# Second attention's context: two sums earlier, the last one later, and three copies on another engine

## The chip, the cores and the metric

One core of a Trainium2 chip runs the kernel as one launch. Times are device microseconds; the median of three runs of the kernel before is 765.72 us (765.58 to 767.6). The profile is of one further execution.

## The reference, cut to what matters

```python
# x: (8, 64, 64, 64) float32
x = x + _L0_conv_ref(_ln_c(x), ...)      # first attention, group norm
t = _to_tokens(x)
t = t + _L0_ffn_ref(_ln_t(t), ...)       # mixture of experts
x = _from_tokens(t, x)
x = x + _L1_conv_ref(_ln_c(x), ...)      # second attention: the change is here
t = _to_tokens(x)
t = t + _L1_ffn_ref(_ln_t(t), ...)       # batch norm, recurrence over 1024 steps

def _L1_conv_ref(x, Wk, bk, Wq, bq, Wv, bv, Wr, br, head_count):   # 8 heads
    k = relu(_conv1x1(x, Wk, bk)); q = relu(_conv1x1(x, Wq, bq)); v = _conv1x1(x, Wv, bv)
    context  = einsum('bhkn,bhvn->bhkv', k, v)        # sum over all 4096 positions
    attended = einsum('bhkv,bhkn->bhvn', context, q)
    return _conv1x1(attended, Wr, br)
```

The second attention has no softmax. Its context is a sum over all positions of an image, so the kernel makes one pass over the data that builds the context, folds the output weights `Wr` into it (one 128 x 128 matrix per pair of images), and then a second pass that multiplies that matrix with `q` and adds the result to `x`.

## The kernel before

Two images lie side by side on the 128 partitions, so there are four pairs; each has 4096 positions, worked in chunks of 512, 8 a pair and 32 in all. Each engine has its own program, a loop over slots; in a slot it does its own step for several chunks at different stages (chunk `slot + 6` is being turned while chunk `slot` is summed into the context). Engines wait for each other by semaphores alone, and each works strictly in the order written. The first and the last slots of a loop are written out, which lets work be put `ahead` of or `behind` a certain slot; the slots between run in a hardware loop.

**The context pass** (class `LinearAttention`, methods at lines 826 to 932) has slots 0 to 31 (and a lead-in). In slot s TensorE multiplies chunk s's keys with its normalised positions into a 65-column block (line 830), transposes chunk s+3 (842), makes keys of chunk s+2 (856), in odd slots queries of two chunks (865), and turns chunk s+6 (264). VectorE does the statistics of chunk s+5 (272), centres chunk s+4 (305), copies chunk s's block out of the accumulator (926) and adds the key bias to chunk s+2 (932). GpSimd scales chunk s+4 (318) and combines the statistics of chunk s+5 (281 to 292). ScalarE computes the reciprocal deviation of chunk s+4 (309, 313), applies the key relu (885), copies a transpose (891) and makes one half of a query block (898). SyncE loads chunks and moves each pair of chunks' queries home with four DMAs (818), in order behind the query blocks on ScalarE.

**The context of a pair** (class `LinearContext`) is made when its 8 blocks are there: a sum over the 8 blocks (`sums`, 969), two column copies and two diagonals out of it (`parts`, 975 and 979), a transpose by TensorE (`turn`, 987), a copy back (`turned_back`, 993), a product with the value weights (`product`, 999 and 1002), the head blocks cut out (`heads`, 1011), the product with `Wr` (`mixed`, 1020) and a copy to its place (`mix_out`, 1026). Every operation on VectorE in this class is a link of a chain: it raises one semaphore, and VectorE waits for it before it goes on. Pair 0 is made by itself (slots 24 to 27), so that the second pass can begin; pairs 1 to 3 together, from slot 31 to apply slot 0.

**The apply pass** (class `LinearApply`) has slots -3 to 31, and its steps -7 to -4 are begun behind slots 28 to 31 of the context pass. In apply slot s VectorE centres chunk s+3 (305), does the statistics of chunk s+4 (272), adds attention, bias and `x` of chunk s+6 (`scalar_tensor_tensor`, 1153) and takes the batch norm's statistics of chunk s+1 (1158). ScalarE computes the reciprocal deviation (309, 313), prepares the mix weights (1116, which wait for `mix_out` at the first chunk of pair 0 and of pair 1), and copies two results out of the accumulators (1122, 1129). TensorE multiplies with the mix weights (1076), with the weights of the recurrence (1084), transposes (1094) and turns (264). SyncE stores chunk s+6 twice, on chip (1057) and to DRAM (1058). The add of line 1153 writes one of two buffers, so it first waits until both stores of the chunk two before are done:

```python
dve.wait_ge((s.xc0, s.xc1)[two], 32 * half)
nc.vector.scalar_tensor_tensor(self.xst[two], self.zP[two][:, :], m.w("br1"), m.X[:, cols(i)], ...)
```

After the apply pass come the batch norm's factors and the recurrence, which need all of it.

## Time and profile before

| | before |
|---|---|
| median of 3 runs | 765.72 us (765.58 to 767.6) |
| profiled execution | 764.53 us, its span 762.7 us |
| TensorE matmul busy | 670.5 us (88%) |
| VectorE busy | 635.7 us (83%) |
| ScalarE busy | 477.7 us (63%) |
| GpSimd busy | 454.4 us (60%) |

The span is the time from the first to the last instruction of the trace; the profiled execution's own time is 1.83 us longer. In a timeline each row is one instruction or a run of the same instruction: start and duration in us, engine, line, operation, output and input, and, in brackets, how long the engine stood idle before it and which instruction ended that. A row may overlap the next by some tens of ns, since engines pipeline.

### The profile page before, as it was taken

What the parts mean: (1) busy time and instruction counts of PE and PEld (TensorE: products, weight loads), DVE (VectorE), ACT (ScalarE), POOL (GpSimd) and SP (SyncE); (2) the same over time, 40 slices, a digit from 0 to 9 for tenths busy, and PEclk for the clock granted to TensorE, in tenths of its full rate; (3) what the DMA queues carried; (4) which work ended last, traced back from release to release, by engine and by line L of the source; (5) the groups of instructions that cost most, each with busy time, mean ns of one, the idle gap of its engine ahead of it and who ended that gap; (6) DMA issues with size and microseconds to landing.
All of it is one profiled execution on the core that took longest, in us unless ns stands there. A gap on an engine that the chain in (4) does not pass through costs nothing. (4 is left out here: it accounts for less than half of the span.)

```text
span 762.7 us, 17402 instructions
## 1 busy us (share of the span) xinstructions
PE 670.5 (88%) x4218; PEld 388.7 (51%) x4246; DVE 635.7 (83%) x1897; ACT 477.7 (63%) x1053; POOL 454.4 (60%) x911
## 2 busy tenths in 40 slices
PE   5999999786899999999899889999997999949970
PEld 3666666333544444444434335777664555528860
DVE  4999996899688788878877878778868999959997
ACT  3666677167778777778775223666652565538970
POOL 4855565433677777777777675666624666640660
PEclk9999999999799999999999999999999999988995
DMA  5212221014354445444434311555535444410019
GB/s 188 79 60 73 70 71 34 1 52 151 103 134 115 133 121 133 127 121 120 128 110 124 83 57 56 167 167 165 165 71 193 151 181 165 178 43 1 1 79 363
DMA packets 45795, 86.44 MB, mean 113 GB/s; under 512 B 6448, under 2 KB 6576, under 8 KB 45616
## 3 DMA queue, kind: packets, MB, share of 16 engines
q1 hardware_dynamic: 45744, 85.85, 36.3%
q8 instruction: 21, 0.34, 0.2%
q14 instruction: 30, 0.25, 0.1%
HBM read 18.71 MB, written 16.78 MB: 47 GB/s over the span
## 5 line engine op out<-in xcount | busy, mean ns | idle before, releaser
L318 POOL TENSOR_TENSOR YA<-YA 128x512 f32<-128x512 f32 x96 | 100.1, 1042 | 99.6 <-DVE YA L305 67.9
L1644 DVE TENSOR_TENSOR YA<-PS,YA 128x512 f32<-128x512 f32 x192 | 125.2, 683 | 21.4 <-PE PS L1539 16.9
L272 DVE BATCH_NORM_STATS2 YA<-PS 128x6 f32<-128x64 f32 x768 | 109.7, 216 | 22.8 <-PE PS L264 10.8
L1559 PE MATMUL PS<-YA 128*64 128x512 f32 x512 | 123.8, 605 | 0.0
L1475 ACT ACTIVATE YA<-YA,small 64x256 f32 (+1 forms) x128 | 107.5, 840 | 4.7 <-DVE small L1269 1.4
L1406 POOL TENSOR_TENSOR YA<-YA 128x512 f32<-128x512 f32 x64 | 81.5, 1277 | 33.2 <-ACT YA L1465 33.2
L309 ACT ACTIVATE YA<-YA,W 128x8 f32<-128x8 f32 x96 | 28.7, 299 | 82.7 <-POOL YA L292 82.6
L264 PE MATMUL PS<-W,YA 128*128 128x128 f32 x384 | 61.9, 285 | 13.9 <-DMA YA<-x_dram 7.2
L1539 PE MATMUL PS<-YA 128*128 128x512 bf16 x171 | 62.3, 386 | 9.0 <-DVE YA L1644 3.6
L305 DVE TENSOR_TENSOR YA<-PS,YA 128x512 f32<-128x512 f32 x96 | 65.4, 681 | 5.0 <-POOL YA L286 2.4
L1465 ACT COPY YA<-PS 128x512 f32<-128x512 f32 x64 | 37.6, 587 | 50.8 <-PE PS L1559 47.5
L264 PEld LDWEIGHTS PS<-W,YA 128*128 128x128 f32 x384 | 44.9, 144 | 47.6 <-issue 36.5
L1559 PEld LDWEIGHTS PS<-YA 128*64 128x64 f32 x512 | 31.1, 135 | 53.8 <-issue 39.1
L1539 PEld LDWEIGHTS PS<-YA 128*128 128x128 bf16 x192 | 16.1, 97 | 73.0 <-DVE YA L1644 51.8
L1414 POOL TENSOR_TENSOR YA<-YA 128x512 f32<-128x512 f32 x32 | 40.8, 1274 | 20.8 <-ACT YA L1493 20.8
L1845 DVE TENSOR_SCALAR PS<-YA,small 128x256 f32 (+1 forms) x112 | 47.9, 485 | 1.6 <-ACT work L1854 0.7
L1717 DVE TENSOR_TENSOR X<-X,PS 128x512 f32 (+1 forms) x32 | 22.0, 686 | 27.5 <-PE PS L1559 26.5
L1887 POOL TENSOR_TENSOR X<-X,YA 128x256 f32<-128x256 f32 x32 | 26.1, 926 | 28.5 <-ACT YA L1854 28.5
L455 ACT ACTIVATE YA<-PS,small 128x512 f32<-128x512 f32 x32 | 22.0, 687 | 33.2 <-DVE small L527 33.2
L1213 PE MATMUL PS<-X,work 128*128 128x512 f32 x64 | 34.5, 643 | 8.4 <-DVE YA L1218 5.2
L208 PE MATMUL PS<-W,YA 128*128 128x144 f32 x256 | 38.5, 294 | 1.2 <-issue 1.0
L208 PEld LDWEIGHTS PS<-W,YA 128*128 128x128 f32 x256 | 37.4, 198 | 3.5 <-issue 2.7
(198 smaller groups left out, 1579.6 us busy)
## 6 DMA issues: line engine op xcount, KB each, us to landing
YA<-YA SPq DMA_DIRECT2D x192, 128.0 KB, 2.3
YA<-x_dram SPq DMA_DIRECT2D x64, 256.0 KB, 2.8
X<-YA SPq DMA_DIRECT2D x64, 256.0 KB, 2.4
YA<-X SPq DMA_DIRECT2D x32, 256.0 KB, 2.4
x_scratch<-YA SPq DMA_DIRECT2D x32, 256.0 KB, 2.3
out_dram<-X SPq DMA_DIRECT2D x16, 512.0 KB, 5.4
W<-wpk_dram SPq DMA_DIRECT2D x1, 1032.0 KB, 6.3
YA<-mpk_dram SPq DMA_DIRECT2D x1, 778.0 KB, 5.2
```

What stands on the lines that cost most here:

```text
L208: mm = nc.tensor.matmul(centered(P + 2 * E)[:, t, :], xst[:, t * P:(t + 1) * P], both, start=True, stop=True)
L264: mm = nc.tensor.transpose(side.tok[par][:, t * P:(t + 1) * P], xst[:, t * P:(t + 1) * P], m.w("I"))
L272: ins = nc.vector.bn_stats(side.st[par][:, 6 * g:6 * (g + 1)], side.tok[par][:, g * C:(g + 1) * C])
L305: nc.vector.tensor_tensor(views(side.xT[four]), views(side.tok[par][:, :]), mean, ALU.subtract).then_inc(s.cent, 1)
L318: nc.gpsimd.tensor_tensor(views(side.xT[four]), views(side.xT[four]), groups(side.rstd[par]), ALU.mult).then_inc(s.norm, 1)
L1406: nc.gpsimd.tensor_tensor(xg[q], xg[q], dup[four][q % 2], ALU.mult).then_inc(s.xgp, 1)
L1414: nc.gpsimd.tensor_tensor(xst[four], xst[four], xin[two], ALU.add).then_inc(s.xa, 1)
L1475: nc.scalar.activation(tst[two][odd * C:(odd + 1) * C, :].rearrange("p (r h c) -> p c r h", h=2, c=C)[:, :, :, h], Yr[q, cols(a, C), cols( ...
L1539: nc.tensor.matmul(gbD[q % 2][:, :], sel[:, q * P:(q + 1) * P], gT[two], start=True, stop=True).then_inc(s.bcd, 1)
L1559: mm = nc.tensor.matmul(moP[h * C:(h + 1) * C, :], mw("WE")[:, e * C:(e + 1) * C], xg[2 * e + h], start=False, stop=(e == E // 2 - 1), ski ...
L1644: nc.vector.tensor_tensor(xg[q], gbD[q % 2][:, :], dup[four][q % 2], ALU.mult).then_inc(s.xgd, 1)
L1845: nc.vector.tensor_scalar(as_column(bank[h][par]), column(Ws, h, j), r.ba, None, ALU.mult).then_inc(u[h], 1)
```

## The change

Pair 0: its sum and diagonals stay on VectorE behind slot 24; its two column copies go to ScalarE behind slot 25, its turned-back copy to ScalarE behind slot 26, its head blocks to VectorE behind slot 27, its copy out to ScalarE behind slot 28. TensorE's three steps for it move one slot on, to 26, 27 and 28. Pairs 1 and 2 are summed one at a time behind slots 27 and 28 (before: together behind slot 29). Pair 3 is summed behind the apply step of slot 31, where it stood ahead of it; the diagonals of pairs 1 to 3 go behind apply slot -3. Their column copies, turned-back copy and copy out go to ScalarE, behind slot 31 and apply slots -2 and 0. The one semaphore of the chain becomes one for each kind of operation, so VectorE no longer waits behind each of its own.

```diff
--- before.py
+++ after.py
@@ -726,11 +726,11 @@
         ctx, app = self.context, self.apply
 
         def ahead(s):
-            if s == NCH - 7:
+            if s == NCH - 6:
                 ctx.turn(pe, FIRST_PAIR)
-            elif s == NCH - 6:
+            elif s == NCH - 5:
                 ctx.product(pe, FIRST_PAIR)
-            elif s == NCH - 5:
+            elif s == NCH - 4:
                 ctx.mixed(pe, FIRST_PAIR)
 
         def behind(s):
@@ -747,9 +747,26 @@
         steps(pe, 8, lambda k, u: app.tensor(pe, k, u), ahead_of_apply, start=-3)
 
     def run_scalar(self, act):
-        app = self.apply
-        steps(act, 6, lambda k, u: self.scalar(act, k, u), behind=lambda s: app.begin(app.scalar, act, s), start=0)
-        steps(act, 8, lambda k, u: app.scalar(act, k, u), start=-3)
+        ctx, app = self.context, self.apply
+
+        def behind(s):
+            if s == NCH - 7:
+                ctx.columns(act, FIRST_PAIR)
+            elif s == NCH - 6:
+                ctx.turned_back(act, FIRST_PAIR)
+            elif s == NCH - 4:
+                ctx.mix_out(act, FIRST_PAIR)
+            app.begin(app.scalar, act, s)
+            if s == NCH - 1:
+                ctx.columns(act, OTHER_PAIRS)
+
+        def behind_apply(s):
+            if s == -2:
+                ctx.turned_back(act, OTHER_PAIRS)
+            elif s == 0:
+                ctx.mix_out(act, OTHER_PAIRS)
+        steps(act, 6, lambda k, u: self.scalar(act, k, u), behind=behind, start=0)
+        steps(act, 8, lambda k, u: app.scalar(act, k, u), behind=behind_apply, start=-3)
 
     def run_gpsimd(self, pool):
         app = self.apply
@@ -766,28 +783,22 @@
 
         def behind(s):
             if s == NCH - 8:
-                ctx.sums(dve, FIRST_PAIR, 1)
-                ctx.parts(dve, FIRST_PAIR)
-            elif s == NCH - 7:
-                ctx.turned_back(dve, FIRST_PAIR)
-            elif s == NCH - 6:
+                ctx.sums(dve, FIRST_PAIR)
+                ctx.diagonal(dve, FIRST_PAIR)
+            elif s == NCH - 5:
                 ctx.heads(dve, FIRST_PAIR)
-            elif s == NCH - 5:
-                ctx.mix_out(dve, FIRST_PAIR)
-            elif s == NCH - 3:
-                ctx.sums(dve, (1, 3), 3)
-            elif s == NCH - 1:
-                ctx.sums(dve, (3, 4), 4)
-                ctx.parts(dve, OTHER_PAIRS)
+                ctx.sums(dve, (1, 2))
+            elif s == NCH - 4:
+                ctx.sums(dve, (2, 3))
             app.begin(app.vector, dve, s)
+            if s == NCH - 1:
+                ctx.sums(dve, (3, 4))
 
         def behind_apply(s):
-            if s == -2:
-                ctx.turned_back(dve, OTHER_PAIRS)
+            if s == -3:
+                ctx.diagonal(dve, OTHER_PAIRS)
             elif s == -1:
                 ctx.heads(dve, OTHER_PAIRS)
-            elif s == 0:
-                ctx.mix_out(dve, OTHER_PAIRS)
         steps(dve, 6, lambda k, u: self.vector(dve, k, u), behind=behind, start=0)
         steps(dve, 8, lambda k, u: app.vector(dve, k, u), behind=behind_apply, start=-3)
 
@@ -942,17 +953,12 @@
 
     def __init__(self, nc, m, r, a1):
         self.nc, self.m, self.r, self.a1 = nc, m, r, a1
-        self.s = m.sems("c1", "zero", "d", "tp", "ctx", "mix")
+        self.s = m.sems("c1", "zero", "sum", "part", "diag", "tp", "back", "ctx", "head", "mix", "out")
         self.D = C + 1
         self.sum, self.kx = r.cut(PAIRS * self.D), r.cut(PAIRS * C)
         self.back, self.head, self.diag = [r.cut(PAIRS * n) for n in (P, P, C)]
         self.mix = m.work[:, 0:PAIRS * P]
         self.bank = m.PS[7]
-        self.link = chain(self.s.d)
-
-    def done(self, pairs, n):
-
-        return n if pairs == FIRST_PAIR else 9 + 1 + n
 
     def by_pair(self, ap, pairs, width, q=slice(0, P)):
         return ap[q, pairs[0] * width:pairs[1] * width].rearrange("p (a c) -> p a c", c=width)
@@ -963,37 +969,43 @@
     def zeros(self, pool):
         self.nc.gpsimd.memset(self.head, 0.0).then_inc(self.s.zero, 1)
 
-    def sums(self, dve, pairs, chunks):
-        dve.wait_ge(self.a1.kxs, PER * chunks)
+    def sums(self, dve, pairs):
+        dve.wait_ge(self.a1.kxs, PER * pairs[1])
         v = self.r.kx.rearrange("p (a j c) -> p a c j", j=PER, c=self.D)[:, pairs[0]:pairs[1], :, :]
-        self.link(dve, self.nc.vector.tensor_reduce(self.by_pair(self.sum, pairs, self.D), v, AX.X, ALU.add))
-
-    def parts(self, dve, pairs):
-        n = pairs[1] - pairs[0]
+        self.nc.vector.tensor_reduce(self.by_pair(self.sum, pairs, self.D), v, AX.X, ALU.add).then_inc(self.s.sum, 1)
+
+    def columns(self, act, pairs):
+        act.wait_ge(self.s.sum, pairs[1])
         for h in range(2):
             q = slice(h * C, (h + 1) * C)
-            self.link(dve, self.nc.vector.tensor_copy(self.by_pair(self.kx, pairs, C, q),
-                                                      self.by_pair(self.sum, pairs, self.D, q)[:, :, 1 - h:1 - h + C]))
+            self.nc.scalar.copy(self.by_pair(self.kx, pairs, C, q),
+                                self.by_pair(self.sum, pairs, self.D, q)[:, :, 1 - h:1 - h + C]).then_inc(self.s.part, 1)
+
+    def diagonal(self, dve, pairs):
+        n = pairs[1] - pairs[0]
+        dve.wait_ge(self.s.sum, pairs[1])
         for h in range(2):
             q = slice(h * C, (h + 1) * C)
-            self.link(dve, self.nc.vector.tensor_tensor(
+            self.nc.vector.tensor_tensor(
                 self.by_pair(self.diag, pairs, C, q), self.m.w("I2")[q, :].unsqueeze(1).to_broadcast([C, n, C]),
-                self.by_pair(self.sum, pairs, self.D, q)[:, :, h * C:h * C + 1].to_broadcast([C, n, C]), ALU.mult))
+                self.by_pair(self.sum, pairs, self.D, q)[:, :, h * C:h * C + 1].to_broadcast([C, n, C]),
+                ALU.mult).then_inc(self.s.diag, 1)
 
     def turn(self, pe, pairs):
-        pe.wait_ge(self.s.d, self.done(pairs, 3))
+        pe.wait_ge(self.s.part, 2 * (1 + pairs[0]))
         for a in range(*pairs):
             at = (a - pairs[0]) * P
             mm = self.nc.tensor.transpose(self.bank[0:C, at:at + P], self.kx[:, a * C:(a + 1) * C], self.m.w("I"))
         mm.then_inc(self.s.tp, 1)
 
-    def turned_back(self, dve, pairs):
-        dve.wait_ge(self.s.tp, 1 + pairs[0])
+    def turned_back(self, act, pairs):
+        act.wait_ge(self.s.tp, 1 + pairs[0])
         up = slice(0, C)
-        self.link(dve, self.nc.vector.tensor_copy(self.back[up, pairs[0] * P:pairs[1] * P], self.in_bank(pairs, P, up)))
+        self.nc.scalar.copy(self.back[up, pairs[0] * P:pairs[1] * P], self.in_bank(pairs, P, up)).then_inc(self.s.back, 1)
 
     def product(self, pe, pairs):
-        pe.wait_ge(self.s.d, self.done(pairs, 6))
+        pe.wait_ge(self.s.back, 1 + pairs[0])
+        pe.wait_ge(self.s.diag, 2 * (1 + pairs[0]))
         for h in range(2):
             q = slice(h * C, (h + 1) * C)
             self.nc.tensor.matmul(self.in_bank(pairs, C, q), self.m.w("WV1")[0:C, 0:C],
@@ -1008,25 +1020,25 @@
         dve.wait_ge(self.s.ctx, 1 + pairs[0])
         for h in range(2):
             q = slice(h * C, (h + 1) * C)
-            self.link(dve, self.nc.vector.tensor_tensor(
+            self.nc.vector.tensor_tensor(
                 self.by_pair(self.head, pairs, P, q)[:, :, h * C:(h + 1) * C],
                 self.in_bank(pairs, C, q).rearrange("p (a c) -> p a c", c=C),
-                self.m.w("HEAD")[q, :].unsqueeze(1).to_broadcast([C, n, C]), ALU.mult))
+                self.m.w("HEAD")[q, :].unsqueeze(1).to_broadcast([C, n, C]), ALU.mult).then_inc(self.s.head, 1)
 
     def mixed(self, pe, pairs):
-        pe.wait_ge(self.s.d, self.done(pairs, 8))
+        pe.wait_ge(self.s.head, 2 * (1 + pairs[0]))
         for a in range(*pairs):
             at = (a - pairs[0]) * P
             mm = self.nc.tensor.matmul(self.bank[:, at:at + P], self.head[:, a * P:(a + 1) * P], self.m.w("WR1"),
                                        start=True, stop=True)
         mm.then_inc(self.s.mix, 1)
 
-    def mix_out(self, dve, pairs):
-        dve.wait_ge(self.s.mix, 1 + pairs[0])
-        self.link(dve, self.nc.vector.tensor_copy(self.mix[:, pairs[0] * P:pairs[1] * P], self.in_bank(pairs, P)))
+    def mix_out(self, act, pairs):
+        act.wait_ge(self.s.mix, 1 + pairs[0])
+        self.nc.scalar.copy(self.mix[:, pairs[0] * P:pairs[1] * P], self.in_bank(pairs, P)).then_inc(self.s.out, 1)
 
     def wait_mix(self, eng, pairs):
-        eng.wait_ge(self.s.d, self.done(pairs, 9))
+        eng.wait_ge(self.s.out, 1 + pairs[0])
 
 
 class LinearApply:
```

## Rows read from the trace of the kernel before

**Rows 1.** Two stretches: busy PE, PEld, DVE, ACT, POOL; PEclk, DMA share, GB/s.

```profile
577.00:594.00 17.00, 12.31 (x56) 7.85 (x57) 14.39 (x55) 6.25 (x19) 9.18 (x29) 0.90 0.39 146
594.00:640.00 46.00, 44.61 (x188) 23.97 (x187) 45.62 (x171) 27.15 (x75) 30.42 (x90) 1.00 0.46 170
```

**Rows 2.** Timeline of TensorE: start, duration, line, operation [idle before, what ended it].

```profile
553.45 0.30 PE L987 MATMUL PS<-W,YA 128*64 128x128 f32 x1 [2.14 <-DVE YA L975]
...
561.34 0.49 PE L1020 MATMUL PS<-W,YA 128*128 128x128 f32 x2 [1.17 <-DVE YA L1011]
561.76 0.69 PE L830 MATMUL PS<-YA 128*64 128x65 f32 x16
...
564.87 0.69 PE L830 MATMUL PS<-YA 128*64 128x65 f32 x16
...
579.59 1.08 PE L264 MATMUL PS<-W,YA 128*128 128x128 f32 x4 [3.40 <-DVE YA L305]
...
584.70 0.54 PE L999 MATMUL PS<-YA,W 64*64 64x192 f32 x4 [0.91 <-DVE YA L993]
```

**Rows 3.** Timeline of VectorE.

```profile
551.51 1.05 DVE L969 TENSOR_REDUCE YA<-YA 128x65 f32<-128x520 f32 x1
552.59 0.81 DVE L975 COPY YA<-YA 64x64 f32<-64x64 f32 x2
...
555.12 0.69 DVE L305 TENSOR_TENSOR YA<-PS,YA 128x512 f32<-128x512 f32 x1
...
563.96 0.69 DVE L932 TENSOR_TENSOR YA<-PS,W 128x512 f32<-128x512 f32 x1 [0.55 <-PE PS L856]
...
569.65 2.01 DVE L969 TENSOR_REDUCE YA<-YA 128x130 f32<-128x1040 f32 x1
...
574.14 1.08 DVE L969 TENSOR_REDUCE YA<-YA 128x65 f32<-128x520 f32 x1
...
576.79 1.15 DVE L272 BATCH_NORM_STATS2 YA<-PS 128x6 f32<-128x64 f32 x8
577.97 0.75 DVE L1153 SCALAR_TENSOR_TENSOR YA<-PS,W,X 128x512 f32<-128x512 f32 x1
578.75 0.69 DVE L305 TENSOR_TENSOR YA<-PS,YA 128x512 f32<-128x512 f32 x1
...
588.15 0.70 DVE L1158 BATCH_NORM_STATS2 small<-PS 128x6 f32<-128x512 f32 x1 [0.73 <-ACT YA L1122]
...
593.48 0.54 DVE L1026 COPY work<-PS 128x384 f32<-128x384 f32 x1
594.05 0.69 DVE L305 TENSOR_TENSOR YA<-PS,YA 128x512 f32<-128x512 f32 x1
```

**Rows 4.** Timeline of ScalarE.

```profile
558.19 0.30 ACT L309 ACTIVATE YA<-YA,W 128x8 f32<-128x8 f32 x1 [0.57 <-POOL YA L292]
...
559.81 0.68 ACT L898 ACTIVATE YA<-PS,W 128x512 f32<-128x512 f32 x1
...
579.37 0.30 ACT L309 ACTIVATE YA<-YA,W 128x8 f32<-128x8 f32 x1 [6.18 <-POOL YA L292]
...
582.41 0.30 ACT L309 ACTIVATE YA<-YA,W 128x8 f32<-128x8 f32 x1 [2.21 <-POOL YA L292]
...
583.39 0.58 ACT L1129 COPY YA<-PS 128x512 f32<-128x512 f32 x1
```

**Rows 5.** Timeline of SyncE, issues: last query moves, store of chunk 0 to DRAM.

```profile
572.19 1.11 SPq L818 DMA_DIRECT2D YA<-YA  x2
...
573.98 0.59 SPq L1058 DMA_DIRECT2D x_scratch<-YA  x1
```

**Rows 6.** DMA issues, 573 to 574.4, then whole page: count, size, us to landing.

```profile
x_scratch<-YA SPq DMA_DIRECT2D x1, 256.0 KB, 2.5
...
x_scratch<-YA SPq DMA_DIRECT2D x32, 256.0 KB, 2.3
```

**Rows 7.** Groups by form, ScalarE: count | busy, mean ns | idle before.

```profile
L630 ACT COPY YA<-PS 64x256 f32<-64x256 f32 x2 | 0.7, 360 | 11.4 <-PE PS L625 11.4
```

## Prediction

> **What bounds the kernel now.** First the busy times by stretch [rows 1]. From 594 us on VectorE is busy 45.62 of 46 us: the apply slots run at VectorE's pace, and what shifts their start shifts the end. Before that no engine is full: from 577 to 594 TensorE is busy 12.31 of 17 us, at a mean clock of 0.90, and VectorE 14.39. So the stage around the change is a chain of waits, and there it can gain. I call the 32 chunk slots of second attention "slots", those of the apply loop "apply slots" (-3 to 31).
>
> The timelines of the engines name the waits. TensorE [rows 2] idles 2.14 us at 553.45 for pair 0's column copies, 1.17 us at 561.34 for its head blocks, and 3.40 us at 579.59, where the third turn of the apply loop waits for the first centring on VectorE. VectorE [rows 3] does the context work in line: sum 1.05, copies 0.81 and diagonals in slot 24; a 2.01 us sum of two pairs in slot 29; in slot 31 the last sum, copies and diagonals, from 574.14 until the statistics of chunk 0 at 576.79. ScalarE stands idle 6.18 us before 579.37 [rows 4].
>
> **Part 1: pair 0, slots 24 to 28.** VectorE loses two copies in slot 24 (0.81, and 0.03 of wait behind each link of the sum's chain) and goes from the sum's end, 552.56, into the diagonals: slot 25 begins 0.9 earlier, its centring about 1.05 earlier, at 554.05 and not 555.12 [rows 3] (the two copies, the links' waits and the pause ahead of that centring). The turn no longer stands ahead of TensorE's slot 25, so the 2.14 us wait goes. What is late next is TensorE's last normalisation transpose in slot 25 (it waits for that centring, 0.3 us), then the product in slot 27, which needs ScalarE's copy behind slot 26's work. From the centring to ScalarE's rstd of slot 26 it was 555.12 to 558.19 = 3.07 us by way of GpSimd [rows 3, 4]: now 554.05 + 3.07 = 557.1. From there to the end of the slot's last activation it was 558.19 to 560.49 = 2.3: 559.4. Then the copy of 64 x 128.
>
> No ScalarE copy of these widths is in the trace. The nearest rows [rows 4, 7] are 64 x 256 in 0.36 us and 128 x 512 in 0.58; I take 0.25 for 64 and 128 columns, 0.35 for 192, 0.48 for 384, on the line through these two, rounded. The ends are 0.2 and 0.58 each. The first two, in slot 25, end while TensorE is still at its transpose (at 0.58 they would add 0.5 there, but the copy of slot 26 is later still); mix_out in slot 28 is nobody's wait but the next mix weight's.
>
> So the product starts at about 559.6 less 0.1 of overlap and takes 0.6, an estimate from the two mixed passes' 0.49; the slot's context matmuls start at 560.1, 1.65 us before their 561.76 [rows 2]. From there it was 2.20 us to VectorE's bias add (563.96), now at 562.3; the head blocks follow it (0.6 to their start, within its 0.69; some 0.5 long, an estimate under the 0.81 of the two copies) and end at 563.4. TensorE is free at 560.1 + 3.11 = 563.2, waits 0.2, runs the mixed matmuls (561.34 to 561.76 = 0.42) and starts slot 28's at 563.85 instead of 564.87. Part 1 gains 1.0 us, of waits that were 3.3; 1.4 of it went into the wait for ScalarE's copy in slot 27. Bounds: 0 (that copy 1 us later) to 1.6 (mixed hidden).
>
> The sums of pairs 1 and 2 (1.05 each, where one of 2.01 was) stand in slots 27 and 28 behind the bias add, before a copy that waits for TensorE anyway; they cost nothing, or at most 0.1. The last activations of the stage keep their distance to TensorE, so ScalarE's last query block, whose end SyncE waits for until 572.19 [rows 5], ends at 571.15.
>
> **Part 2: the last pair, slots 31 to apply slot 1.** With the 2.01 us sum gone from slot 29 the residual sum of chunk 0 comes 1.6 us earlier, but its stores do not: SyncE issues in order, and ahead of them stand the last query moves, which wait for that last query block (moves at 572.19 for 1.11 us, store of chunk 0 to DRAM at 573.98). All of this moves by 1.0 only. The store lands 2.5 us after its issue [rows 6]: 572.98 + 2.5 = 575.5. The median of all 32 such stores is 2.3, which gives the near end, 575.3; the far one is 576.5, if part 1 brings nothing.
>
> That matters because the change turns the order in slot 31. Before, the last sum, copies and diagonals came first and chunk 2's residual sum followed at 577.97, when chunk 0's stores (it writes their buffer) were long home at 576.5. Now the statistics of chunk 0 take the place of the last sum, 1.0 earlier than its 574.14, so they end at 573.1 + 1.15 = 574.2, and chunk 2's residual sum is next: it waits 1.3 us for the store, a wait that the trace of before doesn't show, and behind it stand the last sum of the context, the centring of chunk 0 and the rest of VectorE's queue; behind the sum wait ScalarE's columns and its rstd, behind the centring TensorE's third turn.
>
> On this point the Trainium skill speaks against the change: its page DMA: Bandwidth & Descriptors, section Rules for kernel authors, says to issue a DMA early, compute, and wait on its semaphore late. By that rule the 1.05 us sum belongs ahead of the wait, and with it there the stage would end about 1 us earlier still. The order in the trace of before agrees with the rule: no DMA wait is seen at 577.97.
>
> From 575.5: residual sum to 576.2, last sum to 577.25, centring of chunk 0 at 577.2 (578.75 before: 1.5 gained). ScalarE's two column copies take 577.25 to 577.85, rstd of chunk 0 starts at 577.85 (579.37). The diagonals lie behind apply slot -3's work, where VectorE would wait for GpSimd otherwise. The next rstd follows 3.04 us after the first (579.37 to 582.41) by way of GpSimd: 580.9. To the end of the copy at 583.39 it was 1.56, of which 0.2 waited for TensorE: 582.25; the turned-back copy, 0.48 less 0.1: 582.65. The product starts there and not at 584.70 [rows 2]: 2.05 gained. TensorE, ScalarE and VectorE then follow each other as before: 3.45 us to the statistics at 588.15, so 586.1, with the head blocks behind them. From these to 594.05 it was 5.90, of which mix_out on VectorE 0.57 (593.48 to 594.05) now lies on ScalarE beside VectorE's work: 5.33, so 591.4. The first full apply slot starts 2.65 us earlier; I say 2.7 (rounding of the copies).
>
> TensorE's idle before the third turn becomes some 2.7 us instead of 3.40; the clock of 0.90 mean may or may not dip again. Dipped, it delays a transpose by 0.2 us; I take nothing.
>
> **Sum.** In the profiled execution: 764.53 (span 762.7 and 1.83 around it) - 2.7 = 761.8. The median of the runs, 765.72, stands 1.19 above the profiled time; on it the forecast is 763.0.
>
> **Rivals.**
> A. The store doesn't bind (it is home by 574.1). Then everything from chunk 2's residual sum on is 1.4 us earlier, of which some 1.2 last, since the GpSimd chain takes part: gain 3.9, 761.8. For it: the trace of before shows no such wait. Against: SyncE can't issue before 572.3, so the store would have to land within 1.1 us of its issue, where the median is 2.3.
> B. Part 1 brings nothing, because ScalarE's copies keep TensorE waiting as long as VectorE did, or the store lands 1 us later in the traffic of four moves and four stores. Then chunk 2's residual sum starts at 576.5 and the gain is 2.7 - 1.0 = 1.7: 764.0, within the bound. For it: three of the six new steps wait for an engine that takes its work in order, and in slot 26 I already count 1.4 us of wait.
> C. Slower: the apply loop falls into a worse cadence. It is entered with ScalarE's mix_out ahead of an rstd and TensorE's mixed matmuls closer to the loop; if then VectorE waits 0.2 us in each of 28 slots for a copy by ScalarE, that is 5.6 - 2.7 = 2.9 lost: 768.6. From 0.1 us a slot on the gain is gone. Against: VectorE has 0.4 us idle in 46 now, and an engine that is full catches up with a late start of the others; TensorE's 44.61 busy of 46 is near enough to full that I don't exclude it.
>
> **How the numbers follow.** This kernel's runs tell 0.3% (2.3 us) from no change: faster is under 763.4, slower over 768.0. Forecast 0.58 (own range 762.2 to 763.8; 0.52 of it under 763.4), A 0.08, B 0.25, C 0.09. Faster 0.60, same 0.31, slower 0.09. The range runs from A's side, 761.3, to B's far side, 765.3; C and the tails stay out.
>
> **What would show it.** Right: no idle of TensorE in slot 25; some 1.4 us of it ahead of the product in slot 27; VectorE idle about 1.3 us ahead of chunk 2's residual sum, released by a DMA (x_scratch); the statistics of apply slot -1 at about 586.1; full apply slots from 591.4 in unchanged rhythm to the end. Wrong: VectorE at that sum without idle (A), query block at 572 (B), idle of VectorE inside the loop (C).

## The result and the profile after

| | before | after | ratio, 95% interval |
|---|---|---|---|
| first comparison (14 runs each) | 765.72 us | 763.91 us | 0.9975 [0.9964, 0.9986] |
| second comparison (33 and 12 runs) | 765.2 us | 763.97 us | 0.999 [0.9973, 1.0006] |
| profiled execution (span) | 764.53 us (762.7) | 764.03 us (762.2) | |

By the ratios the change gains 0.0025 x 765.72 = 1.9 us in the first comparison and 0.001 x 765.2 = 0.8 us in the second, whose interval includes no change. The forecast was 763.0 us, so the result is 0.9 us above it, inside the range. By the bound set there (763.4) it counts as no change, to which I gave 0.31, and not as faster, to which I gave 0.60. Medians here and below are of all runs (those of `sum_first` hold one of 2287 us), the ratios of the fast ones alone, so a ratio need not be the quotient of two medians.

The page's first part shows nothing of it (engine, busy us, share of the span, instructions):

```profile
PE 670.3 (88%) x4218; PEld 389.4 (51%) x4246; DVE 632.8 (83%) x1890; ACT 479.3 (63%) x1061; POOL 454.7 (60%) x911
```

VectorE lost 2.9 us of busy time and ScalarE gained 1.6, but the totals say little of a chain of waits. Line numbers differ from kernel to kernel by what the edits add. TensorE's timeline after, against [rows 2]:

```profile
554.22 0.63 PE L264 MATMUL PS<-W,YA 128*128 128x128 f32 x4 [0.73 <-DVE YA L305]
554.70 0.30 PE L998 MATMUL PS<-W,YA 128*64 128x128 f32 x1
...
558.76 0.33 PE L1011 MATMUL PS<-YA,W 64*64 64x64 f32 x4 [1.67 <-ACT YA L1004]
...
563.14 0.69 PE L841 MATMUL PS<-YA 128*64 128x65 f32 x16
...
579.11 0.77 PE L264 MATMUL PS<-W,YA 128*128 128x128 f32 x4 [4.70 <-DVE YA L305]
...
584.25 0.54 PE L1011 MATMUL PS<-YA,W 64*64 64x192 f32 x4 [0.77 <-ACT YA L1004]
```

Pair 0's turn (line 998) no longer waits: the 2.14 us before it are gone. In their place stand 0.73 us before the last normalisation turn (0.3 forecast) and 1.67 us before the product, released by ScalarE's copy as forecast (1.4). But the third turn of the apply loop waits 4.70 us, where it was 3.40 and should have been 2.7. VectorE, against [rows 3], tells why:

```profile
550.57 1.09 DVE L975 TENSOR_REDUCE YA<-YA 128x65 f32<-128x520 f32 x1
...
553.38 0.69 DVE L305 TENSOR_TENSOR YA<-PS,YA 128x512 f32<-128x512 f32 x1
...
572.25 1.14 DVE L272 BATCH_NORM_STATS2 YA<-PS 128x6 f32<-128x64 f32 x8
576.64 0.75 DVE L1165 SCALAR_TENSOR_TENSOR YA<-PS,W,X 128x512 f32<-128x512 f32 x1 [3.25 <-DMA x_scratch<-YA]
577.31 1.06 DVE L975 TENSOR_REDUCE YA<-YA 128x65 f32<-128x520 f32 x1
578.27 0.70 DVE L305 TENSOR_TENSOR YA<-PS,YA 128x512 f32<-128x512 f32 x1
...
580.57 0.91 DVE L989 TENSOR_TENSOR YA<-W,YA 64x192 f32<-64x192 f32 x2
...
587.69 0.70 DVE L1170 BATCH_NORM_STATS2 small<-PS 128x6 f32<-128x512 f32 x1 [0.36 <-ACT YA L1134]
...
593.02 0.68 DVE L305 TENSOR_TENSOR YA<-PS,YA 128x512 f32<-128x512 f32 x1
```

Chunk 2's residual sum does wait for the store of chunk 0, as forecast, but 3.25 us and not 1.3. Everything from the last sum of the context on stands behind that wait. ScalarE, against [rows 4]:

```profile
558.46 0.25 ACT L1004 COPY YA<-PS 64x128 f32<-64x128 f32 x1
...
578.40 0.72 ACT L981 COPY YA<-YA 64x192 f32<-64x192 f32 x2 [6.96 <-DVE YA L975]
579.15 0.30 ACT L309 ACTIVATE YA<-YA,W 128x8 f32<-128x8 f32 x1
...
582.52 0.30 ACT L309 ACTIVATE YA<-YA,W 128x8 f32<-128x8 f32 x1 [2.53 <-POOL YA L292]
...
583.72 0.47 ACT L1004 COPY YA<-PS 64x384 f32<-64x384 f32 x1
...
592.74 0.50 ACT L1038 COPY work<-PS 128x384 f32<-128x384 f32 x1
```

The copies that no row of before showed take 0.25, 0.72 for the two column copies, 0.47 and 0.50 us; forecast 0.25, 0.6 to 0.7, 0.48 and 0.48.

**A ruler.** All that lies ahead of pair 0's sum is the same code in every kernel here, yet that sum starts between 550.2 and 552.9 us in single executions, and from the first full apply slot (the centring that [rows 3] end with) to the end of the trace it is 167.8 to 169.4 us, without order by kernel. So I measure the stage between: from the start of pair 0's sum. Before it is 594.05 - 551.51 = 42.54 us (42.55 unrounded, as are the distances below), after 593.02 - 550.57 = 42.45: this one execution gained 0.1 in the stage and not 2.65. Its -0.50 us came from an earlier sum (-0.94), this 0.1, 0.07 outside the trace and a longer way behind (+0.61).

The first candidate was in the DMA view of after, 572.5 to 574 us (queues: packets, MB, share of 16 engines; issues: count, size, us to landing; against [rows 6]):

```profile
q8 instruction: 1, 0.02, 5.5%
...
x_scratch<-YA SPq DMA_DIRECT2D x1, 256.0 KB, 4.3
```

SyncE issued the store at 572.25. A packet of instructions, 16 KB, stood from 572.88 on one of the 16 DMA engines for 1.31 us. Fifteen of the store's sixteen parts were in by 574.71 and the last at 576.52, so it landed after 4.3 us and not 2.5.

### The profile page after: what moved, and what is told of

The parts are those of the page before. It is cut to its first block and busy times, and to the rows that moved or that the text cites. A ratio compares the mean times of both kernels' runs of the same rounds, so it can differ in the third digit from the quotient of the medians.

```text
span 762.2 us, 17400 instructions
## 1 busy us (share of the span) xinstructions
PE 670.3 (88%) x4218; PEld 389.4 (51%) x4246; DVE 632.8 (83%) x1890; ACT 479.3 (63%) x1061; POOL 454.7 (60%) x911
```

## Experiments

Asked was where the forecast gain of 2.65 us had gone. Held against each other: the fetch beside the awaited store (bound to a place in the program, or by chance of the execution); the order on VectorE, which puts the sum behind that wait; TensorE's clock; terms of the sum mis-sized. All distances first, from the start of pair 0's sum, in us. "rstd" is ScalarE's reciprocal deviation (line 309) of chunks 0 and 1, the "later product" TensorE's product for pairs 1 to 3; "low" is where the granted clock stood at 0.50 (1.2 GHz).

| kernel | chunk 0's store issued | chunk 2's residual sum | rstd 0, rstd 1 | later product | first full slot | low |
|---|---|---|---|---|---|---|
| before | 22.48 | 26.46 | 27.86, 30.91 | 33.19 | 42.55 | third turn and behind |
| before_again | 23.96 | 27.99 | 29.39, 32.44 | 34.73 | 44.09 | pair 0; third turn and behind |
| after | 21.68 | 26.07 | 28.58, 31.95 | 33.67 | 42.45 | third turn and behind |
| after_again | 21.69 | 24.31 | 26.81, 30.18 | 31.91 | 40.69 | behind the third turn |
| fetch_moved | 21.67 | 24.29 | 26.79, 30.15 | 31.88 | 42.31 | later product and behind |
| four_buffers | 23.06 | 24.14 | 26.63, 29.99 | 31.72 | 40.50 | slots 26 and 27 |
| sum_first | 23.24 | 25.86 | 26.93, 30.03 | 31.76 | 42.21 | pair 0; behind the product |
| kept_busy | 21.69 | 24.31 | 26.82, 30.18 | 31.91 | 42.05 | behind the product |
| first_pair_only | 21.68 | 25.63 | 27.04, 30.09 | 32.48 | 44.20 | later product and behind, twice as long |
| last_pairs_only | 23.96 | 26.59 | 29.09, 32.46 | 34.18 | 42.96 | pair 0; third turn and behind |
| busy_all | 21.70 | 24.31 | 26.85, 30.22 | 31.95 | 40.73 | nowhere |
| busy_all_four_buffers | 21.68 | 22.75 | 25.25, 28.62 | 30.35 | 39.14 | nowhere |
| busy_all_sum_first | 21.68 | 24.30 | 25.39, 28.50 | 30.23 | 39.01 | nowhere |
| before_busy | 22.47 | 26.49 | 27.89, 30.94 | 33.22 | 42.58 | nowhere |

### The changed kernel again, and other fetches

`after_again` has no edit.

> The changed kernel once more, for a second trace of it. Theory 1: VectorE's 3.25 us of idle ahead of chunk 2's residual sum is chunk 0's DRAM store, held up because an instruction fetch of 16 KB runs on one of the 16 DMA engines just then; the fetch belongs to a place in the program, so it comes again: idle 2.8 to 3.5 us, store 4 us or more from issue to landing, one instruction packet within 1 us of the store's issue. Theory 2: the store is slow by its own traffic (four query moves, four stores): the same idle, with or without a fetch beside it. Theory 3: chance of that one execution: idle near 1.4 us, store near 2.5. Time against the kernel before: 0.997 by all three.

`fetch_moved` puts 14 small copies into ScalarE's program, so that its fetches fall elsewhere:

```diff
+    def fill(self, act, at, n):
+        for j in range(at, at + n):
+            self.nc.scalar.copy(self.spare[:, j:j + 1], self.m.w("one"))
             if s == NCH - 7:
                 ctx.columns(act, FIRST_PAIR)
+                self.fill(act, 0, 8)
             elif s == NCH - 6:
                 ctx.turned_back(act, FIRST_PAIR)
+                self.fill(act, 8, 6)
```

> The changed kernel with 14 copies of one column by ScalarE put into its idle time behind slots 25 (8) and 26 (6), so that whatever ScalarE fetches of its program is fetched 14 instructions earlier. Theory 1, and the fetch is ScalarE's: no instruction packet beside chunk 0's stores, store back to 2.5 us, idle ahead of chunk 2's residual sum 1.2 to 1.6 us, time 1.0 to 1.6 us under the changed kernel. Theory 1, but the fetch is another engine's: fetch and idle stay (3.2). Theory 2: fetch gone and idle still 3 us. The copies themselves cost 0 to 0.4 us.

Measured: 763.97 us, 0.999 [0.9973, 1.0006], and 764.43 us, 0.9998 [0.9985, 1.0012]. VectorE of after_again at chunk 2's residual sum, and TensorE at the third turn:

```profile
575.95 0.75 DVE L1165 SCALAR_TENSOR_TENSOR YA<-PS,W,X 128x512 f32<-128x512 f32 x1 [1.47 <-DMA x_scratch<-YA]
```

```profile
578.42 0.63 PE L264 MATMUL PS<-W,YA 128*128 128x128 f32 x4 [2.91 <-DVE YA L305]
```

The same program, no fetch on the store: it lands 2.5 us after its issue, VectorE waits 1.47 and TensorE 2.91 us, and the stage is 40.69 us, 1.76 shorter than in the first execution. So the fetch is not bound to one point of the program. In each of the fourteen profiled executions one packet of 16 KB falls into this part of the stage, 22.3 to 30.6 us behind pair 0's sum; in after it came at 22.31, in after_again at 27.60. As it was absent beside the store without the edit too, fetch_moved could not test what moves it: its wait is as in after_again. That the fetch delays the store is read from these fourteen executions and was not brought about by an edit. In eleven no packet of instructions stood beside chunk 0's store, and it landed 2.5 us after its issue in every one; in three it did, and the store landed after 4.3 us (after), 3.5 and 3.5 us. The latter two are the kernel before, again and with its waits filled. DMA view of before_busy, 574.3 to 575.2 us, and VectorE at chunk 2's residual sum:

```profile
q8 instruction: 1, 0.02, 6.1%
...
x_scratch<-YA SPq DMA_DIRECT2D x1, 256.0 KB, 3.5
```

```profile
578.35 0.75 DVE L1170 SCALAR_TENSOR_TENSOR YA<-PS,W,X 128x512 f32<-128x512 f32 x1
```

Issued at 574.33 it landed at 577.87, and VectorE, which comes at 578.35, does not notice. In the changed kernel the sum waits for the store, and the same fetch counts in full. The Trainium skill, Runtime: NRT & Kernel Launch, section Instruction fetch mechanics, says that a sequencer fetches 16 KiB blocks by its own DMA queue and that this is mostly hidden; the trace of before_busy agrees, that of after does not: 1.76 us.

What the packet holds up is open in part. In all three executions it begins within 0.02 us of an issue by SyncE, and that issue is longer: 1.27 to 1.69 us, where every other issue from 18 to 45 us behind pair 0's sum takes under 0.7. SyncE in after (the packet stands at 572.88), then in before_busy (574.35):

```profile
572.25 0.60 SPq L1070 DMA_DIRECT2D x_scratch<-YA  x1
572.89 1.69 SPq L1069 DMA_DIRECT2D X<-YA  x1
```

```profile
574.33 1.28 SPq L1073 DMA_DIRECT2D x_scratch<-YA  x1
```

In the two executions of the kernel before it is the store's own issue, 0.7 us longer, so of the 1.0 us by which the store is late there most may be SyncE's. In after the store had been issued before the packet came, so there it is the transfer that was late.

Yet fetch_moved's stage is 42.31 us. Its first difference from after_again stands behind the later product. A window of 1 us (columns as in [rows 1]), then TensorE:

```profile
583.00:584.00 1.00, 1.00 (x3) 0.82 (x3) 1.00 (x6) 0.56 (x3) 0.24 (x2) 0.50 0.57 215
```

```profile
583.48 1.91 PE L1095 MATMUL PS<-YA,work 128*128 128x512 f32 x2
```

The granted clock is 0.50, and two matmuls that take 1.02 us at full clock take 1.91. There it is all on the path: 42.31 - 40.69 = 1.6 us. In after_again it is low from 580 to 583, ahead of the product, where TensorE has waits to spare; that costs nothing, since busy_all (below), where it is never low, has a stage of 40.73 us and after_again one of 40.69.

### The sum ahead of the wait

`sum_first` moves one step back ahead of the apply step; `four_buffers` gives the residual sum four buffers, so that chunk 2 waits for no store:

```diff
             elif s == NCH - 4:
                 ctx.sums(dve, (2, 3))
-            app.begin(app.vector, dve, s)
-            if s == NCH - 1:
+            elif s == NCH - 1:
                 ctx.sums(dve, (3, 4))
+            app.begin(app.vector, dve, s)
```

> The changed kernel with one edit undone: pair 3's sum stands ahead of the apply step in slot 31 again. The 1.06 us sum then lies inside the wait for the store. If the wait sets the stage (theories 1 and 2): idle ahead of chunk 2's residual sum 1.0 us shorter, the centring of chunk 0 1.0 us earlier behind that sum's start, ScalarE's columns earlier by more than 2 us; time 0.8 to 1.1 us under the changed kernel. Rival (the sum ahead of the statistics delays GpSimd's first combine, and with it all that follows): time the same or up to 0.5 us longer.

```diff
-        self.xst, self.side, self.xs = a1.xst, a1.side, a1.xs
+        self.xst, self.side, self.xs = a1.xst + a1.ek, a1.side, a1.xs
...
-                dve.wait_ge((s.xc0, s.xc1)[two], 32 * half)
+            if isinstance(i, int) and i in (2, 3):
+                dve.wait_ge(self.a1.s.ekt, NCH)
+            if after(i, SIDES):
+                dve.wait_ge((s.xc0, s.xc1, s.xc2, s.xc3)[four], 32 * (k + (u + 6) // SIDES))
```

> The changed kernel with four buffers for the residual sum instead of two (the other two are key buffers that are free by then), each with its own semaphore: chunk 2's residual sum then waits for no store. Theories 1 and 2: the idle ahead of it falls to 0.1 or less (it follows the statistics of chunk 0 directly), the centring of chunk 0 comes 3 us earlier against slot 24's sum, the first full apply slot some 2.5 us earlier, and the time falls by 2.0 to 2.8 us against the changed kernel. Rival: the wait is not what sets the stage (GpSimd's chain or ScalarE's copies come last anyway): the time falls by less than 0.8.

Measured: 762.03 us, 0.9962 [0.9945, 0.9978], and 762.47 us, 0.9962 [0.9947, 0.9977]. VectorE of sum_first, then of four_buffers:

```profile
575.85 1.08 DVE L975 TENSOR_REDUCE YA<-YA 128x65 f32<-128x520 f32 x1
576.86 1.13 DVE L272 BATCH_NORM_STATS2 YA<-PS 128x6 f32<-128x64 f32 x8
578.35 0.75 DVE L1165 SCALAR_TENSOR_TENSOR YA<-PS,W,X 128x512 f32<-128x512 f32 x1 [0.36 <-DMA x_scratch<-YA]
```

```profile
574.17 1.14 DVE L272 BATCH_NORM_STATS2 YA<-PS 128x6 f32<-128x64 f32 x8
575.23 0.73 DVE L1169 SCALAR_TENSOR_TENSOR YA<-PS,W,X 128x512 f32<-128x512 f32 x1
```

With the sum ahead, 0.36 us of the wait is left; with four buffers none. From the store's issue to rstd 0 after_again has 26.81 - 21.69 = 5.12 us, sum_first 26.93 - 23.24 = 3.69 and four_buffers 26.63 - 23.06 = 3.57: 1.4 and 1.55 shorter. This bears out the rule of the Trainium skill that the forecast had weighed (DMA: Bandwidth & Descriptors, section Rules for kernel authors: wait late); the trace agrees, with more than the "about 1 us" I gave it. In both profiled executions the clock then took it back: it was low over pair 0's slots, which shows as a store issued 1.4 to 1.55 us later, and in sum_first behind the product as well.

### Is the low clock one of the changed kernel's making?

`before_again` is the kernel before, unedited. `kept_busy` gives TensorE spare matmuls in the two longest waits:

```diff
+    def idle_work(self, pe, bank, n):
+        for _ in range(n):
+            self.nc.tensor.matmul(self.m.PS[bank][:, :], self.m.w("I"), self.m.W[:, 0:CH], start=True, stop=True)
...
             elif s == NCH - 5:
+                pe.wait_ge(self.s.cent, NCH - 1)
+                self.idle_work(pe, 0, 1)
                 ctx.product(pe, FIRST_PAIR)
...
+        def between_z_and_turn(pe):
+            pe.wait_ge(self.s.eqb, NCH // 2)
+            self.idle_work(pe, 2, 2)
...
+            if isinstance(i, int) and i == 2:
+                self.idle(pe)
```

> The kernel before once more, for a second trace. Theory 4: within this stage the distance from pair 0's sum to the first full apply slot is 42.55 us in the first trace of before and 40.69 in the second trace of the changed kernel, where nothing came in the way, so the change is worth 1.9 us, and two things that differ from execution to execution take part of it: an instruction fetch beside an awaited store (first trace of the changed kernel: 1.8 us), and a stretch of the 1.2 GHz clock where TensorE is on the path. In before no DMA is waited for and its distance should repeat within 0.3 us, unless the clock falls on pair 0's matmuls or on the later product: then 43.5 to 44.5. Rival: the stage varies by 2 us without any such event beside it.

> The changed kernel with idle work for TensorE (results not used): one 128x512 matmul ahead of pair 0's product in slot 27 and two ahead of the third turn, inside waits of 1.7 and 2.9 us. Theory 4: no stretch at 1.2 GHz in this stage any more, so the product, the mix and the recurrence weights' matmuls behind it keep their 0.5 to 1.0 us each; distance from pair 0's sum to the first full slot 40.2 to 40.8 unless a fetch meets the store; time 0.3 to 1.0 us under the changed kernel's mean. Rival (the clock's stretch does no harm in the mean, and the added matmuls delay the turn): time the same or up to 1 us longer.

Measured: before_again, one run, 767.32 us; kept_busy 764.39 us, 0.9988 [0.9974, 1.0002]. A window of before_again, and one of kept_busy with TensorE beside it:

```profile
556.00:557.00 1.00, 1.00 (x10) 0.88 (x7) 0.97 (x5) 0.00 (x0) 0.00 (x0) 0.50 0.00 0
```

```profile
587.00:588.00 1.00, 1.00 (x2) 0.35 (x2) 0.77 (x2) 0.00 (x0) 0.96 (x3) 0.50 0.30 111
```

```profile
579.44 0.63 PE L264 MATMUL PS<-W,YA 128*128 128x128 f32 x4 [1.20 <-DVE YA L305]
...
583.06 0.63 PE L264 MATMUL PS<-W,YA 128*128 128x128 f32 x4 [1.08 <-DVE YA L305]
...
584.57 0.54 PE L1022 MATMUL PS<-YA,W 64*64 64x192 f32 x4 [0.89 <-ACT YA L1015]
...
586.79 1.91 PE L1107 MATMUL PS<-YA,W 128*128 128x512 f32 x2
```

The kernel before has it too, in this execution over pair 0's slots, where it makes the store 1.5 us later than in the first. So the low clock is not of the change's making. Two filled waits do not keep it away: with 1.20, 1.08 and 0.89 us of idle left it fell behind the third, and the stage is 42.05, 1.36 over after_again.

### Each part alone

`first_pair_only` leaves the last pair's columns, diagonals and copies on VectorE ahead of slot 31's apply step, as before (the sums of pairs 1 and 2 in slots 27 and 28); `last_pairs_only` leaves pair 0 on VectorE and a slot earlier on TensorE, as before, and both sums in slot 29:

```diff
-            app.begin(app.vector, dve, s)
-            if s == NCH - 1:
+            elif s == NCH - 1:
                 ctx.sums(dve, (3, 4))
+                ctx.columns(dve, OTHER_PAIRS)
+                ctx.diagonal(dve, OTHER_PAIRS)
+            app.begin(app.vector, dve, s)
```

```diff
                 ctx.sums(dve, FIRST_PAIR)
+                ctx.columns(dve, FIRST_PAIR)
                 ctx.diagonal(dve, FIRST_PAIR)
-            elif s == NCH - 5:
+            elif s == NCH - 7:
+                ctx.turned_back(dve, FIRST_PAIR)
+            elif s == NCH - 6:
                 ctx.heads(dve, FIRST_PAIR)
+            elif s == NCH - 5:
+                ctx.mix_out(dve, FIRST_PAIR)
+            elif s == NCH - 3:
                 ctx.sums(dve, (1, 2))
-            elif s == NCH - 4:
                 ctx.sums(dve, (2, 3))
```

> Part 1 of the change alone: pair 0 as changed, pairs 1 and 2 summed in slots 27 and 28, but pair 3's sum, the copies and the diagonals of pairs 1 to 3 on VectorE as before. Prediction's working: ScalarE's last query block 1.0 earlier (0.8 by the traces), and the 2.01 us sum gone from slot 29. No wait for a store at chunk 2's residual sum, since VectorE's 2.6 us of context work stands ahead of it; distance to the first full slot 42.55 - 1.4 = 41.1 or a little less (VectorE comes 1.6 earlier to slot 31, mix_out and turned-back copy still on it). Time 1.0 to 1.6 under before. Rival (part 1 is eaten by TensorE's new wait or its clock): 0 to 0.4 under before.

> Part 2 alone: pair 0 and the place of the sums of pairs 1 and 2 (slot 29, two of 1.06) as before, pair 3's sum behind its slot's work and three copies on ScalarE. The query block is as late as before, so chunk 0's store lands at 24.97 from pair 0's sum, chunk 2's residual sum follows at 25.1 and the first full slot 16.4 later: 41.5, 1.0 under before. With a fetch on the store 43.2. Time 0.4 to 1.0 under before. Rival (the wait is as long as what it replaces): the same as before within 0.3.

Measured: 765.62 us, 1.0003 [0.9991, 1.0015], and 765.47 us, 0.9996 [0.9979, 1.0013]. Neither half alone shows in the time. In the stage both do. Part 1 alone reaches rstd 0 at 27.04 (before 27.86) and the later product at 32.48 (33.19): 0.7 to 0.8 us, until the clock, low from that product on and for twice as long (6.8 us), costs some 2.4 (11.72 us from it to the first full slot, 9.36 in before). Part 2 alone stands beside before_again, which had the same low clock over pair 0: 44.09 - 42.96 = 1.13 us. Together 0.71 + 1.13 = 1.84, near what the whole change has in undisturbed executions, 42.55 - 40.69 = 1.86; each of the three is read from one pair of executions.

### All of TensorE's waits filled

`busy_all` fills four waits: ahead of pair 0's product, of the second pass's turns of chunks 2 and 3, and of the later product. Two more add four buffers or the sum first to it, and `before_busy` fills the waits of the kernel before:

```diff
+    def idle_work(self, pe, bank, widths):
+        for n in widths:
+            self.nc.tensor.matmul(self.m.PS[bank][:, 0:n], self.m.w("I"), self.m.W[:, 0:n], start=True, stop=True)
...
+                self.idle_work(pe, 0, (512,))
                 ctx.product(pe, FIRST_PAIR)
...
+                self.idle_work(pe, 2, (256,))
                 ctx.product(pe, OTHER_PAIRS)
...
+        def before_turn(pe, i):
+            if i == 2:
+                pe.wait_ge(self.s.eqb, NCH // 2)
+                self.idle_work(pe, 2, (512, 512, 256))
+            elif i == 3:
+                self.idle_work(pe, 2, (512,))
...
+            if isinstance(i, int):
+                self.before_turn(pe, i)
```

> The changed kernel with idle work for TensorE (results not used) in all four waits of the stage: 512 columns ahead of pair 0's product, 512 + 512 + 256 ahead of the third turn, 512 ahead of the fourth, 256 ahead of the later product. With idle work in the first two waits alone, the clock still fell, onto the later product and the matmuls behind it (1.36 us). Theory 4a: it is the waits of 1.2, 1.1 and 0.9 us one behind the other that bring it down; filled, the stage runs at 2.4 GHz throughout, the distance from pair 0's sum to the first full slot is 40.7, and the time is 0.8 to 1.6 us under that of the kernel with two waits filled (0.9988 of before), so 0.9968 to 0.9978 of before. Rival: the clock falls all the same somewhere in these 20 us, or the added work delays a turn by more than 0.3: time as with two waits filled, or longer.

> Idle work in the same four waits (512, 512, 512, 256 columns, since the wait ahead of the third turn is shorter here) and four buffers for the residual sum. By theory 4a the wait for the store and the stretches at 1.2 GHz are both gone: distance to the first full slot 39.1 (40.50 in the trace with four buffers, less the 1.4 that the clock took there in slots 26 and 27), time 3.0 to 4.0 us under before: 0.9948 to 0.9961. Rival: the clock falls all the same: as four buffers alone (0.9962) or longer.

> Idle work in the four waits (512; 512 + 256; 256; 256 columns) and pair 3's sum ahead of the apply step again. The trace with the sum ahead showed 42.21 to the first full slot, of it 1.4 to 1.5 by the clock in slots 26 and 27 and 1.6 behind the later product: without both 39.2. By theory 4a time 3.0 to 4.0 us under before (0.9948 to 0.9961). Rival: as the sum ahead alone (0.9962) or longer.

> The kernel before with idle work for TensorE (results not used) in its own waits: 512 + 512 columns ahead of pair 0's turn, 512 ahead of its mix, 512 + 512 + 512 ahead of the third turn of the apply loop, 256 ahead of the later product. Theory 4a says that the clock takes its toll of the kernel before and of the changed one alike, by chance of where it falls, and that the change itself is worth 1.85 us: then no stretch at 1.2 GHz in this stage, distance from pair 0's sum to the first full slot 42.3 to 42.7, and 0.9965 to 0.9980 of before, 1.2 to 2.4 us over the changed kernel with its four waits filled (0.9947). Rival: without the clock's stretches the two kernels are equal: 0.9947 here too.

| kernel | median | ratio to before, 95% interval |
|---|---|---|
| busy_all (6 runs) | 761.92 us | 0.9947 [0.9931, 0.9964] |
| busy_all_four_buffers (6 runs) | 761.6 us | 0.9948 [0.9932, 0.9965] |
| busy_all_sum_first (6 runs) | 762.88 us | 0.9953 [0.9937, 0.9969] |
| before_busy (12 runs) | 765.8 us | 0.9996 [0.9983, 1.0009] |

Windows of busy_all over pair 0's slots and the second pass's start, TensorE's waits in it, and the window of before_busy over the second pass's start:

```profile
553.00:564.00 11.00, 9.30 (x97) 6.02 (x99) 7.49 (x27) 6.83 (x18) 5.11 (x13) 1.00 0.29 65
577.00:594.00 17.00, 14.34 (x71) 8.62 (x71) 14.63 (x57) 8.82 (x26) 9.88 (x27) 1.00 0.42 156
```

```profile
577.90 0.63 PE L264 MATMUL PS<-W,YA 128*128 128x128 f32 x4 [0.79 <-DVE YA L305]
...
581.53 0.63 PE L264 MATMUL PS<-W,YA 128*128 128x128 f32 x4 [0.22 <-DVE YA L305]
...
583.04 0.54 PE L1026 MATMUL PS<-YA,W 64*64 64x192 f32 x4 [0.46 <-ACT YA L1019]
...
584.80 1.02 PE L1111 MATMUL PS<-YA,W 128*128 128x512 f32 x2
```

```profile
577.00:594.00 17.00, 13.21 (x62) 7.59 (x62) 14.33 (x56) 6.02 (x19) 9.21 (x29) 1.00 0.42 156
```

Where the waits are filled the clock stays at 1.00 (2.4 GHz; a mean of 0.90 over the second pass's start in [rows 1]) in all four profiled executions, and each distance is within 0.2 us of what was expected: 40.73, 39.14, 39.01 and 42.58. So at full clock the change is worth 42.58 - 40.73 = 1.85 us in the stage, and the better order, or the two buffers more, another 1.6 to 1.7.

The times follow less well. For busy_all 0.9968 to 0.9978 was expected, and it came out faster. before_busy should have gained what the low clock costs the kernel before on average and shows nothing (its interval leaves 1.3 us). busy_all is 3.9 us faster than before, of which its stage explains 1.85. Beside before_busy, its profiled execution is 3.77 us faster: 1.85 in the stage, 0.77 ahead of pair 0's sum and 1.15 behind the first full slot, two stretches where the two programs do the same. The 1.15 goes with the clock again: when the recurrence starts, some 90 us behind the first full slot, it is low for 10.2 us in before_busy and for 6.8 in busy_all. Windows of before_busy, then of busy_all, from 95.6 and 97.2 us behind the first full slot on:

```profile
690.00:694.00 4.00, 4.00 (x12) 3.17 (x11) 2.91 (x7) 2.35 (x5) 0.00 (x0) 0.53 0.00 0
```

```profile
689.00:692.00 3.00, 3.00 (x15) 2.60 (x14) 2.33 (x7) 2.77 (x7) 0.00 (x0) 0.96 0.00 0
```

In all fourteen executions it is one of these two: the seven with the longer stretch there take 168.6 to 169.4 us from the first full slot to the end, the seven with the shorter 167.8 to 168.5. The 0.77 I cannot locate; the two executions also ran on different chips, each beside runs of the kernel before on its own chip. And the 1.6 us that the better order gains in the stage at full clock does not show between the three medians of 761.6 to 762.9: in its profiled execution busy_all_sum_first comes to pair 0's sum 1.4 us later than busy_all and takes 1.2 longer behind the first full slot, so differences of that size outside the stage can hide it. What is settled is that all three beat the kernel before; they did not run side by side with the changed kernel, and none of the three is shown better than the others.

## Why the prediction was right and wrong

- **The chain of waits bounds the stage:** borne out. What is moved out of it shortens the stage where nothing disturbs it.
- **Part 1, forecast 1.0 us:** mechanism right, size 0.8. The centring in slot 25 came at 2.81 us behind the sum's start, 0.27 later than forecast (554.05 - 551.51 = 2.54): it gained 0.80, the two copies and their links, and no more for a pause ahead of it. Slot 28 began at 12.57 (563.14 - 550.57) where 12.34 was forecast and 13.36 stood before. The copies were sized right.
- **Store and wait, forecast issue 1.0 us earlier, wait 1.3:** step right, sizes near; issue 0.79 earlier, as all of part 1; landing 2.5 after it where no fetch met it, wait 1.47. Rival A, the store that does not bind, falls.
- **rstd 0 at 577.85, that is 26.34 behind the sum's start:** 26.81 in after_again. Of the 0.47, 0.32 come with the residual sum (24.31, forecast 23.99) and 0.21 with ScalarE's column copies (0.72 long; the sum takes 0.6, though two copies at its own 0.35 make 0.7, and the line through the two rows gives 0.31 and not 0.35 for 192 columns), less 0.06 of the last sum between them.
- **3.04 us from rstd 0 to rstd 1, taken over from before:** 3.37. This step failed. The diagonals, which I put at no cost behind apply slot -3, run beside GpSimd's work on the next statistics. GpSimd in after, then in sum_first:

```profile
580.84 0.34 POOL L281 TENSOR_TENSOR YA<-YA 128x16 f32<-128x16 f32 x1
581.13 0.41 POOL L282 TENSOR_TENSOR YA<-YA 128x8 f32<-128x8 f32 x1
```

```profile
581.10 0.22 POOL L281 TENSOR_TENSOR YA<-YA 128x16 f32<-128x16 f32 x1
581.27 0.21 POOL L282 TENSOR_TENSOR YA<-YA 128x8 f32<-128x8 f32 x1
```

and VectorE's diagonals in sum_first:

```profile
581.32 0.76 DVE L989 TENSOR_TENSOR YA<-W,YA 64x192 f32<-64x192 f32 x2
```

  In after the diagonals (580.57 to 581.48) lie over both, which take 0.34 and 0.41 us; in sum_first they start later (581.32), over the end of the second, and the two take 0.22 and 0.21, as in the trace of before. They are 0.12 and 0.20 us longer in after, and that is the whole 0.32. The diagonals take 0.91 us in after and 0.76 in sum_first. From rstd 0 to rstd 1 the eight executions with the change's order here have 3.36 to 3.37 us, the two with the sum first 3.10 and 3.11, and the four with the diagonals ahead of slot 31's apply step 3.05. The Trainium skill, GPSIMD Engine Reference, section 1. Specifications, says that GpSimd shares its SBUF interfaces with VectorE and contends with VectorE instructions that have two SBUF inputs; the diagonals read two such tiles, and the trace agrees. It was not tried by itself.
- **From the later product on:** 1.75 forecast and 1.73 measured from rstd 1 to it, 8.75 and 8.78 from it to the first full slot. Right.
- **Together** 39.89 forecast, 40.69 measured: a gain of 1.86 us and not 2.65. The 0.8 are 0.32 + 0.21 - 0.06 up to rstd 0, 0.32 beside GpSimd and 0.01 behind it.
- **"The clock ... I take nothing", at most 0.2 us:** wrong for the stage, and a larger miss in a single execution than any term of the sum. At the third turn, where the forecast looked for it, it costs the stage nothing (42.55 in before, 42.58 in before_busy, where it is never low). But over pair 0's slots or from the later product on, it costs 1.4 to 1.6 us, and some 2.4 in first_pair_only; it lay there in six of the eight executions of kernels with the change or a part of it whose waits were not all filled, and in one of two of before. Which place it hits varies by execution.
- **Rivals:** the time landed at B's 764.0, but B's ground does not hold: part 1 brought 0.8 us, and the store in the traffic of moves and other stores landed in 2.5 us as forecast; the changed kernel's one late store had a fetch beside it. That the median lies in the range is therefore in part luck: the range reached to 765.3 for B's sake, and what it caught was a smaller gain from other causes. C, the worse cadence, did not occur: 168.1 us from the first full slot to the end in after_again against 168.6 before.
- **The first profiled execution**, forecast 761.8, was 764.03: the fetch 1.76, the mis-sized terms 0.80, a start 0.94 earlier and 0.61 more behind the stage make 2.2.

The measured gain, 0.8 to 1.9 us, is no larger than the stage's 1.86 within the noise, which agrees with this; what the two disturbances cost on average could not be measured from single traces.

## What to carry to other kernels

In a stage where no engine is full, size each hand-over from a trace, but ask of each also what it shares with its neighbour: an operation put beside another engine's can lengthen both. Keep work that does not need a DMA ahead of the wait for it. And where the expected gain is some 2 us, look at two executions of the same kernel before explaining one: here one beside which instructions were fetched (1.76 us longer) and a stretch of low clock (1.4 to 2.4) moved single executions by as much as the change did.

## What the runs showed of the hardware that was not expected

- The stretch of 1.2 GHz falls at different places in executions of the same program. Before it fell in kept_busy TensorE had waited 1.20, 1.08 and 0.89 us, with work between; in before_busy, with waits of 0.83, 0.76 and 1.01 us at the same places, it did not fall.
- A packet of instructions (16 KB, 0.88 to 1.31 us on one DMA engine) beside a 256 KB store went with a landing 1.0 to 1.8 us later; in after, one of the store's sixteen parts alone was late. In each of the three a SyncE issue that began with the packet took 0.7 to 1.2 us longer than the others.
- VectorE's and GpSimd's small operations stretch each other: 0.43 to 0.75 us for two on GpSimd, 0.76 to 0.91 for two on VectorE.
